# Second feed-forward product of a graph layer: plain f32 in place of f32r parts

**Profiler page.** The page is one execution under the profiler, slowest core; times in us unless marked ns, Lnnn a source line. Parts: engine busy times, 40 slices in busy tenths (PEclk is TensorE's granted clock), DMA queues, the critical chain, the costliest instruction groups (busy, mean ns, idle before and its releaser), DMA issues. The chain is left out here.

```text
span 2003.9 us, 48900 instructions
## 1 busy us (share of the span) xinstructions
PE 1772.0 (88%) x10178; PEld 1224.6 (61%) x10178; DVE 1655.0 (83%) x3685; ACT 1066.7 (53%) x2579; POOL 1131.0 (56%) x1249
## 2 busy tenths in 40 slices
PE   7968999999999998999999999999934699999997
PEld 5854555555555555555555555555512699999997
DVE  5568998998988998988988898998963588888886
ACT  5554555555555555555555555555531355656554
POOL 3055666666666666666666666666520455555553
PEclk9978999999999999999999999999965799999999
DMA  8626666666666666666666666666534211111110
GB/s 268 220 71 169 189 189 176 187 188 177 192 181 179 187 189 177 189 184 176 189 190 184 178 186 188 185 186 184 168 105 127 67 45 45 46 46 46 46 47 24
DMA packets 159364, 299.04 MB, mean 149 GB/s; under 512 B 54785, under 2 KB 91510, under 8 KB 159333
## 3 DMA queue, kind: packets, MB, share of 16 engines
q0 software_dynamic: 71792, 238.49, 42.1%
q1 hardware_dynamic: 84973, 57.92, 10.0%
q10 hardware_dynamic: 2568, 2.25, 0.4%
HBM read 266.96 MB, written 31.62 MB: 149 GB/s over the span
## 5 line engine op out<-in xcount | busy, mean ns | idle before, releaser
L600 POOL DMA_INDIRECT b_kv<-d_kv,b_idx x880 | 847.7, 963 | 466.8 <-issue 253.8
L773 PE MATMUL b_o_ps<-b_xw,b_sum_w 128*128 128x264 f32 x1760 | 516.8, 417 | 24.9 <-ACT b_lanes L886 19.1
L886 ACT ACTIVATE b_lanes<-b_o_ps 32x264 f32<-32x264 f32 x880 | 325.6, 381 | 322.5 <-DVE t_acc L1014 305.7
L726 PE MATMUL b_q_ps<-q_parts,b_pick_t 128*128 x2640 | 402.0, 283 | 53.2 <-issue 35.9
L956 DVE TENSOR_TENSOR b_prod<-b_kv,b_q_ps 128x512 f32<-128x512 f32 x440 | 300.2, 682 | 124.8 <-DMA b_kv<-d_kv,b_idx 85.8
L726 PEld LDWEIGHTS b_q_ps<-q_parts,b_pick_t 128*128 128x128 bf16 x2640 | 257.0, 97 | 238.7 <-issue 163.2
L773 PEld LDWEIGHTS b_o_ps<-b_xw,b_sum_w 128*128 128x128 f32 x1760 | 303.2, 192 | 136.1 <-issue 41.5
L1002 DVE TENSOR_TENSOR b_xw<-b_kv,b_prob 128x528 f32<-128x528 f32 x440 | 310.9, 706 | 1.4 <-PE b_o_ps L782 1.1
L962 DVE TENSOR_REDUCE b_score<-b_prod 128x16 f32<-128x512 f32 x440 | 299.4, 680 | 4.0
L1014 DVE TENSOR_TENSOR t_acc<-t_acc,b_o_ps 128x264 f32 x660 | 276.4, 419 | 9.4 <-DVE t_acc L1014 0.6
L860 ACT ACTIVATE b_pick_t<-b_hot_ps,b_one 128x512 bf16<-128x512 f32 x221 | 152.0, 688 | 133.6 <-PE b_hot_ps L744 111.6
(11 more groups left out here) (213 smaller groups left out, 2078.6 us busy)
## 6 DMA issues: line engine op xcount, KB each, us to landing
b_kv<-d_kv,b_idx POOLq DMA_INDIRECT x880
d_kv<-a_kvst SPq DMA_DIRECT2D x48, 260.0 KB, 3.5
d_t<-t_acc SPq DMA_DIRECT2D x1, 6445.3 KB
n_t_in<-d_t SPq DMA_DIRECT2D x50, 128.9 KB
n_x_in<-in_x SPq DMA_DIRECT2D x50, 125.0 KB
out<-n_res SPq DMA_DIRECT2D x50, 125.0 KB
a_raw<-in_xT SPq DMA_DIRECT2D x9, 640.0 KB, 7.0
b_lanes<-d_nq SPq DMA_DIRECT2D x111, 32.2 KB
```

The costliest lines, as they stand in the source:

```text
L600: nc.gpsimd.indirect_dma_start(out=kv[:, q * BLK + j, :], out_offset=None, in_=dram["kv"], in_offset=bass.IndirectOffsetOnAxis(ap=idx[:, q ...
L726: last = nc.tensor.matmul(q_ps[pair % 2][:, j % 2, :], pick_t[:, q, j * P:(j + 1) * P], q_parts[:, bass.ds(tile[j % 2], 1), part * DIM:(pa ...
L773: last = nc.tensor.matmul(o_ps[j % 4][:, 0:XC], sum_w[:, j * P:(j + 1) * P], xw[:, j % 4, :], start=True, stop=j < BY_PE)
L886: nc.scalar.activation(lanes[96:P, j, :], o_ps[j % 4][96:P, 0:XC], ACT.Copy).then_inc(cut_copied, 1)
```

**Old kernel.**

- median of 3 runs (lowest, highest): 2006.48 us (2004.63, 2008.32)
- profiled execution, its time: 2005.64 us
- profiled execution, its span: 2003.9 us
- busy: PE / PEld: 1772.0 us (88%) / 1224.6 us (61%)
- busy: DVE / ACT / POOL: 1655.0 us (83%) / 1066.7 us (53%) / 1131.0 us (56%)
- chain that ended last: issue / DVE / POOL / PE: 7% / 7% / 5% / 1%

**Reference program.**

```python
def layer_norm(x, g, b):
    mu = jnp.mean(x, axis=-1, keepdims=True)
    var = jnp.mean((x - mu) ** 2, axis=-1, keepdims=True)
    return (x - mu) * jax.lax.rsqrt(var + EPS) * g + b
...
attn_out = _mhsa(h, edge_bias, src, dst, Wq, Wk, Wv, Wp, bp)   # 8 heads of 32; ends in out @ Wp + bp
h1 = layer_norm(h + attn_out, ln1_g, ln1_b)
ffn_out = jax.nn.gelu(h1 @ W1 + b1, approximate=False) @ W2 + b2
return layer_norm(h1 + ffn_out, ln2_g, ln2_b)
...
x = _layernorm(x + _L0_gnn_ref(...), axis=-1)
```

**Change tried.** The gelu result and W2 stay plain f32 in the second product: one product per block, 8 per tile in place of 24. No parts of either are made. W2 is loaded on SP's queue behind W1, directly into its place, in place of ScalarE's queue at the start of the merge. ScalarE's semaphore for a finished gelu, which the first product of the next tile waits for, and the one for its copy become one.

```diff
-WEIGHTS = {"Wp": (DIM, DIM), "W2": (FFN, DIM)}
+WEIGHTS = {"Wp": (DIM, DIM)}
...
             sp.dma_start(sbuf["W1"][:], dram["W1"].rearrange("(c p) n -> p c n", p=P)).then_inc(w_in, 16)
+            sp.dma_start(sbuf["W2"][:], dram["W2"].rearrange("(c p) n -> p c n", p=P)).then_inc(w_in, 16)
...
-            sp.wait_ge(w_in, 16 * (2 + len(VECTORS)))
+            sp.wait_ge(w_in, 16 * (3 + len(VECTORS)))
...
-        act_hi, act_lo = (sb(n, [P, FC, NT], f32r) for n in ("act_hi", "act_lo"))
...
-                    pe.wait_ge(gelu_done, 2 * t + half + 1)
+                    pe.wait_ge(act_done, 2 * t + half + 1)
...
                 for half in range(2):
-                    pe.wait_ge(act_done, 2 * t + half + 1)
-                    for a, w in ((act_hi, w2_hi), (act_hi, w2_lo), (act_lo, w2_hi)):
-                        if a is act_lo:
-                            pe.wait_ge(act_low, 2 * t + half + 1)
-                        for f in range(4 * half, 4 * half + 4):
-                            ins = nc.tensor.matmul(down_ps[n], a[:, f, :], w[:, f, :],
-                                                   start=(a is act_hi and w is w2_hi and f == 0),
-                                                   stop=(a is act_lo and f == FC - 1))
+                    pe.wait_ge(act_done, 2 * t + half + 1 + 2)
+                    for f in range(4 * half, 4 * half + 4):
+                        ins = nc.tensor.matmul(down_ps[n], act_t[:, f, :], w2[:, f, :], start=(f == 0), stop=(f == FC - 1))
...
-                    ins.then_inc(gelu_done, 1)
-                    act.wait_ge(gelu_done, 2 * t + half + 1 + 2)
-                    nc.scalar.activation(act_hi[:, 4 * half:4 * half + 4, :], act_t[:, 4 * half:4 * half + 4, :],
-                                         ACT.Copy).then_inc(act_done, 1)
-
-            act.sem_inc(gelu_done, 2)
+                    ins.then_inc(act_done, 1)
+
+            act.sem_inc(act_done, 2)
...
-            def low_act(t, half):
-                dve.wait_ge(act_done, 2 * t + half + 1)
-                fs = slice(4 * half, 4 * half + 4)
-                V.tensor_tensor(act_lo[:, fs, :], act_t[:, fs, :], act_hi[:, fs, :], ALU.subtract).then_inc(act_low, 1)
```

**After the run.** Faster: a run takes 0.54% less time than it did.

The changed kernel takes 1997.13 us (median of 6 runs, 1992.57 to 2000.73) against 2007.4 us before (2004.63 to 2011.65): a ratio of 0.9946, 95% interval 0.9926 to 0.9965. It is faster by about 10 us, half a per cent, and the interval leaves out 1; 12 us slower was forecast. The profiled execution after took 1994.62 us with a span of 1992.9 us.

A forecast was written before the change was run, and what follows sets the result against it. TensorE, busy 99.63 of 100 us, was taken to bound the node stage. Dearer f32 products would add 10, 20 or 41 us over 50 tiles, the merge a few either way; 12 us in all gave 2018 us, range 2007 to 2038.

The forecast's parts named there:

- None of that ends a tile as long as TensorE is full: Node stage: removing ScalarE's copies and VectorE's subtractions, about 1.8 us a tile, shortens no tile while TensorE is busy 99.63 of 100 us.
- VectorE's saving and GpSimd's shorter additions: Node stage: subtractions to act_lo go, and GpSimd's additions beside them may get shorter; neither was counted as shortening a tile.
- strongest way to the other side: Node stage: VectorE's and GpSimd's loop sets the period, f32 products cost hardly more than 3.37; 2000 us; faster had chance 0.08.
- The price of a plain f32 product of 256 columns: Node stage, second product: about 0.45 us each if about 0.01 of each 0.115 is fixed; eight replace 3.37 us.
- higher bounds of 0.471 and 0.52: Node stage, one f32 product: 0.471 us straight by columns, 0.52 by the edge stage; eight cost 3.77 or 4.2.
- the 3.58 of the sum: Node stage, second product: eight plain f32 products cost 3.58 us against 3.37, so a tile grows from 8.39 to about 8.60.
- The bound from the edge stage, 0.52: Node stage: two edge-stage f32 products of 264 columns take 1.08 us, giving 0.52 per product and a tile of 9.2 us.
- the forecast's sign: Node stage: 8 plain f32 products cost more than 24 f32r with their waits; tile from 8.39 to about 8.60, 8.79 or 9.2.
- From the transpose to the second product: Node stage: 0.31 us a tile for a transpose, with no change counted.
- the second half's gelu would be in time: Node stage: gelu is ready before the first half's 1.8 us of products end, so no new wait.
- A few us either way were allowed for: Merge stage: part-making of W2 lies beside the store of the sums; W2's load, now behind it, may add or save a few us.

**Why the prediction was wrong.**

**The main cause.** The change is faster because VectorE's two subtractions per tile are gone. They slowed GpSimd's additions, and those additions lay on a loop between VectorE and GpSimd that set the length of a tile: GpSimd adds b2 to h1, adds two vectors to x and takes a root, VectorE's result waits for that root, and VectorE's next tile waits for its result. With the subtractions alone put back into the changed kernel, their results unread, it took 2007.84 us, as the kernel before (ratio 0.9994, 0.9985 to 1.0004). The groups of the node stage, 1600 to 1900 us, show it. Before:

```profile
L1493 POOL TENSOR_TENSOR n_x_b<-n_x_in,w_ln_b 125x256 f32<-125x256 f32 x35 | 40.4, 1155 | 0.0
L1498 POOL TENSOR_TENSOR n_h_b<-n_h,w_b 125x256 f32<-125x256 f32 x35 | 35.1, 1003 | 44.4 <-DVE n_h L1681 44.4
```

After:

```profile
L1496 POOL TENSOR_TENSOR n_h_b<-n_h,w_b 125x256 f32<-125x256 f32 x37 | 26.8, 725 | 46.0 <-DVE n_h L1666 46.0
L1491 POOL TENSOR_TENSOR n_x_b<-n_x_in,w_ln_b 125x256 f32<-125x256 f32 x36 | 26.2, 728 | 0.0
```

The two additions lose (1155 - 728) + (1003 - 725) = 705 ns a tile. By that the loop of 8.39 us would fall to about 7.7, an estimate; TensorE, which needs 8.27, then sets the tile. So 0.18 us a tile is won on the mean (8.437 to 8.255 us), and 8.45 us from the first tile to the last.

The Trainium skill says in "SBUF — State Buffer", section "Who interferes with whom", that a VectorE instruction with two inputs in SBUF contends with a GpSimd instruction that reads SBUF, and that one with at most one input, outside the two-port modes, does not. This case agrees: with one-input statistics of 677 ns in place of the subtractions the additions stay at 728 ns and the tile at 8.26 us, while with the subtractions they take 1162 and 995 ns.

**The step that failed: "None of that ends a tile as long as TensorE is full".** The prediction took TensorE's 99.63 us of 100 as a sign that its 8.39 us per tile were its own work and its waits for the parts, and put VectorE's saving and GpSimd's shorter additions aside as off the path. In this profile the ends of matmuls are modelled, and TensorE's busy time hid waits: in the kernel with the subtractions put back it shows 99.99 us of 100 at a mean tile of 8.41 us, longer than the 8.25 us in which the same products run in the changed kernel. A window of the kernel with the subtractions put back (length, busy time of PE, PEld, DVE, ACT and POOL, granted clock, transfers):

```profile
1700.00:1800.00 100.00, 99.99 (x693) 92.14 (x692) 85.59 (x264) 42.72 (x126) 54.83 (x72) 1.00 0.15 47
```

The chain on the page of before said which loop was in charge: 7% VectorE, 5% GpSimd, 1% TensorE (and 7% issue). So did the waits: from 1600 to 1900 us of the kernel before VectorE never waits for TensorE and 26.7 us for GpSimd's root. The prediction named that loop as its strongest way to the other side, with 2000 us, which is near what came, but gave faster only 0.08.

The order on GpSimd shows the loop from the other side. With GpSimd's third root put ahead of two additions, and nothing else changed in the kernel before, it took 1997.08 us and 8.15 us a tile. TensorE's waits for act_lo vanished there too, so that alone would leave them as a rival; the kernel with the subtractions put back rules it out, as it has 8.41 us a tile with no product that waits for act_lo.

**The terms of the sum.** By the starts of the matmuls of one tile in each trace:

| us | before | forecast change | after |
|---|---|---|---|
| turn of h1 and projection | 0.92 | 0 | 0.93 |
| first product | 3.69 | 0 | 3.66 |
| transpose of the attention, to the second product | 0.33 | 0 | 0.22 |
| second product, to the next turn | 3.45 | +0.21 | 3.46 |
| tile | 8.39 | +0.21 | 8.27 |

- The price of a plain f32 product of 256 columns was set at 0.45 us, with higher bounds of 0.471 and 0.52. It is 3.46 / 8 = 0.4325 us. (Eight at 0.45 make 3.60 and not the 3.58 of the sum, a slip of 0.02.) About 0.01 us had been taken as fixed per f32r product or half of an f32 one, from the first product's 0.115; for 256 columns in f32 a half takes 0.216. The bound from the edge stage, 0.52, does not carry over to the node stage.
- Against the f32r products the forecast's sign is right, and the size about half: with the loop out of the way a tile takes 8.15 us with 24 f32r products and their waits (the kernel before without the subtractions took 1997.57 us), and 8.25 us with 8 plain ones. This loss of 0.1 us a tile stands inside the measured gain; it is read from the traces, and the medians are too near to show it. The Trainium skill gives true f32 as four passes through the array ("FP8 and Floating Point Precision", "TensorE Precision Notes"). The trace is near that: 0.4325 us against 0.47 / 4 = 0.1175 for one f32r product of the same columns, a factor of 3.7, where the parts need three products.
- From the transpose to the second product it is 0.11 us shorter, which the prediction took as unchanged. The kernel before without the subtractions, which keeps ScalarE's copies, still takes 0.34 there.
- That the second half's gelu would be in time was right: the 16 weight loads of the second product after run in one piece, 3.31 us.

**The merge.** A few us either way were allowed for. From its start to the node stage's first turn it takes 98.50 us before and 97.65 after (97.82 with the subtractions put back and 97.67 with statistics in their place, which have the new merge; 98.97 without the subtractions and 98.92 with the root moved, which have the old): about 1 us saved, next to nothing. W2's new place behind the store of the sums shows no cost there.

**What to carry to other kernels.**

Where two loops have nearly the same period, the busier engine need not be the one that sets it: read the chain that ended last, and ask of an engine that is said to be full whether it runs the same instructions in less time elsewhere. An operation that is off the path can still lengthen it by slowing what runs beside it on another engine, so work taken from VectorE is worth looking at through GpSimd's mean durations while it runs. Before work is taken out, try the order: the third root ahead of two additions gave the kernel before as much as the whole change, and by the traces its node stage is about 4 us shorter (402.84 us from the first turn to the last, against 407.08), with all its f32r products in place.

**What the hardware showed that was not expected.**

- The slowing goes both ways, and looks like taking turns: whichever comes second waits. In one tile of the kernel before, the first addition of x (0.72 to 0.75 us on the mean in all these kernels) starts at 1706.97; the subtraction that starts beside it at 1707.10 takes 1.14 us, where the tile's first subtraction takes 0.67; and the second addition of x, which starts during the subtraction, takes 1.17 in place of 0.73. The spans of GpSimd are rough, so the order within them is a reading and was not tested by itself.
- One tensor input is not always enough to be spared. With the root moved ahead, VectorE's n_res, which reads one tensor and two scalars per row, runs beside the first addition of x and takes 815 ns, where it takes 414 in the kernel before; the one-input statistics of 677 ns left the additions at 728.
- The first four f32r products of a half take longer than those that follow others: in the kernel without the subtractions 0.55 us (1705.54 to 1706.09) against 0.47. So a wait there seems to cost more than its own length; it was not tested by itself.
- A plain f32 product of 256 columns, with the granted clock at 1.00, takes 0.4325 us in the node stage; two of 264 columns take 1.08 us in the edge stage at the same granted clock. What makes the edge stage's slower, by about a fifth per column, was not tried.
